# Two transformer layers on one core: ScalarE writes the causal mask ahead of the first attention scores and normalises rows

## The edit

The second matmul of `scores_first` goes for all groups but the very first. In its place ScalarE copies the mask into the PSUM bank, once the maxima of the group before have been read, and the scores are accumulated on it. ScalarE issues that copy behind the exponentials of the group two back. From the third sequence on ScalarE normalises the rows in place of VectorE, as x * rstd + shift, where the shift is -mean * rstd, formed by VectorE and GpSimd. The powers that give rstd for tiles 8 to 31 are taken in three pieces of 8 tiles within the first sequence in place of one of 24 behind it. Two of the first group's four key transfers are issued by ScalarE's queue.

```diff
+        SHIFT = sb("SHIFT", [P, TILES])
...
+        def spread_head(gr, j, par):
+            return (KQ[gr][32 * j + 8:32 * j + 32, :].bitcast(F32)
+                    .rearrange("p (n c) -> p n c", c=256)[:, j:5:4 - j, :],
+                    HL[par][32 * gr + 8 * j:32 * gr + 8 * j + 8, :].bitcast(F32))
... SyncE, spread(b, par)
-                    for j in range(4):
-                        sp.dma_start(KQ[gr][32 * j + 8:32 * j + 32, :].bitcast(F32)
-                                     .rearrange("p (n c) -> p n c", c=256)[:, j:5:4 - j, :],
-                                     HL[par][32 * gr + 8 * j:32 * gr + 8 * j + 8, :].bitcast(F32)).then_inc(km[gr], 16)
+                    for j in range(2 if begins(b) and gr == 0 else 4):
+                        sp.dma_start(*spread_head(gr, j, par)).then_inc(km[gr], 16)
... GpSimd, rstd_tiles(k, variances, cols)
+                if k > 0:
+                    pool.wait_ge(t_neg, 1)
+                    pool.wait_ge(t_rstd, k + 1)
+                    g.tensor_tensor(SHIFT[:, cols], SHIFT[:, cols], RS[:, cols], ALU.mult).then_inc(t_shift, 1)
... GpSimd, sequence(b, par, last)
                     causal_select(b, gr)
+                    if begins(b) and gr > 0:
+                        rstd_tiles(gr + 1, 2, slice(8 * gr, 8 * gr + 8))
...
             sequence(0, 0, False)
-            rstd_tiles(2, 2, slice(8, TILES))
... ScalarE
+            def norm_sequence(b):
+                act.wait_ge(t_tr, b)
+                act.wait_ge(t_shift, 1 if isinstance(b, int) and b < 4 else 4)
+                for t in range(2):
+                    at = 2 * b + t
+                    s.activation(OH2[:, t * 128:(t + 1) * 128], X[:, bass.ds(at * D, D)], ACT.Identity,
+                                 scale=RS[:, bass.ds(at, 1)], bias=SHIFT[:, bass.ds(at, 1)]).then_inc(t_norm, 1)
+
+            def mask_first(n):
+                act.wait_ge(s_max, 3 * n - 2)
+                s.activation(PS[:, 0:512].rearrange("p (j k) -> p j k", k=128),
+                             causal.unsqueeze(1).broadcast_to([P, 4, 128]), ACT.Copy).then_inc(first_mask, 1)
... ScalarE, sequence(b, par, first, last), in each step gr
                     exps(b, gr)
+                    if not last or gr < 2:
+                        mask_first(b * GROUPS + gr + 2)
+                    if gr == 1 and before(b + 2):
+                        norm_sequence(b + 2)
... ScalarE, behind tanh_out(7)
+            act.wait_ge(qk_hi, 2)
+            act.wait_ge(qk_lo, 2)
+            act.wait_ge(k_set, 5)
+            for j in (2, 3):
+                act.dma_start(*spread_head(0, j, 0)).then_inc(km[0], 16)
             split_sequence(1)
+            act.wait_ge(ld_cb, 16)
+            mask_first(1)
             sequence(0, 0, True, False)
... TensorE, scores_first(b, gr)
                 pe.wait_ge(km[gr], 64 * (b + 1))
-                if not begins(b) or gr > 0:
-                    pe.wait_ge(s_max, 3 * n - 2)
                 keys = KM[gr].rearrange("p (j k) -> p j k", k=256)
                 dst = PS[:, 0:512].rearrange("p (j k) -> p j k", k=128)
+                if not begins(b) or gr > 0:
+                    pe.wait_ge(first_mask, n)
+                    mm(dst, QS[gr][:, 0:128], keys[:, :, 0:128], start=False, stop=True, skip_group_check=True
+                       ).then_inc(s_mm, 1)
+                    return
                 mm(dst, QS[gr][:, 0:128], keys[:, :, 0:128], start=True, stop=True, skip_group_check=True)
                 mm(dst, ident_bf, causal.unsqueeze(1).broadcast_to([P, 4, 128]), start=False, stop=True,
                    skip_group_check=True).then_inc(s_mm, 1)
... VectorE, tile_variance(a, b)
+                if a > 0:
+                    v.tensor_scalar(SHIFT[:, a:b], MV[:, a:b], -1.0, None, ALU.mult).then_inc(t_neg, 1)
... VectorE, sequence(b, par, first, last), and around the first call
-                    if gr == 1 and before(b + 2):
-                        norm_sequence(b + 2)
...
-            dve.wait_ge(t_rstd, 2)
             sequence(0, 0, True, False)
-            dve.wait_ge(t_rstd, 3)
```

More of the change, by code:

```diff
@@ L209, in two_layers @@
             sem(n) for n in ("st_mm", "prob", "masked", "pv_mm", "u_cp", "u_tr", "u_rec", "o_norm"))
+        first_mask, t_neg, t_shift = (sem(n) for n in ("first_mask", "t_neg", "t_shift"))
         o_tr, o_cp, o_mm, x3_done = (sem(n) for n in ("o_tr", "o_cp", "o_mm", "x3_done"))
```

## What the kernel has to compute

```python
x = x + _L0_attn_ref(_layernorm(x, axis=-1), ...)
x = x + _L0_ffn_ref(_layernorm(x, axis=-1), ...)      # gated scan over the sequence
x = x + _L1_attn_ref(_layernorm(x, axis=-1), ...)     # the stage of the change
x = x + _L1_ffn_ref(_layernorm(x, axis=-1), ...)      # top 8 of 64 experts, and a shared one

def _L1_attn_ref(x, Wq, Wk, Wv, Wo):                  # 16 heads of 8, 256 positions
    q = split_heads(x @ Wq) + pos[None, None]
    k = split_heads(x @ Wk) + pos[None, None]
    v = split_heads(x @ Wv)
    scores = jnp.einsum('bhqd,bhkd->bhqk', q, k) * DIM_K ** (-0.5)
    scores = jnp.where(causal_mask[None, None], m_inf, scores)
    attn = jax.nn.softmax(scores, axis=-1)
    out = jnp.einsum('bhqk,bhkd->bhqd', attn, v)
    return out.transpose(0, 2, 1, 3).reshape(B, S, E) @ Wo
```

## Baseline

| | before |
|---|---|
| time, median of 3 | 962.07 us |
| time of the profiled execution, and its span | 960.82 us, 959.1 us |
| PE busy | 901.4 us (94%) |
| DVE busy | 779.4 us (81%) |
| ACT busy | 530.2 us (55%) |
| POOL busy | 568.9 us (59%) |

### One profiled run, no edit

How to read it: one execution, slowest core, us unless ns; L and a number is a source line. 1 busy time by engine, 2 the same in 40 slices (tenths; PEclk the granted TensorE clock), 3 DMA queues, 4 the chain that set the end, 5 groups by cost and what they waited for, 6 DMA issues and landing times.

```text
span 959.1 us, 19770 instructions
## 1 busy us (share of the span) xinstructions
PE 901.4 (94%) x5355; PEld 702.4 (73%) x5355; DVE 779.4 (81%) x1753; ACT 530.2 (55%) x878; POOL 568.9 (59%) x668
## 2 busy tenths in 40 slices
PE   3788779999999999999999999999999999999998
PEld 2566557777776777777777777777778778878886
DVE  5886868989889987988788788788788788888664
ACT  0344435655555557665565555555556556656554
POOL 6123555555545567766666667667657657657665
PEclk9999889999999999999999999999999999999999
DMA  9100223333333333333334434434434434434441
GB/s 349 73 0 1 42 35 51 48 50 47 50 46 46 48 48 77 110 111 129 131 111 126 131 112 130 130 108 132 130 107 135 129 104 136 134 98 143 137 130 58
DMA packets 65592, 93.76 MB, mean 98 GB/s; under 512 B 11088, under 2 KB 30672, under 8 KB 65264
## 3 DMA queue, kind: packets, MB, share of 16 engines
q1 hardware_dynamic: 65520, 92.99, 35.7%
HBM read 77.15 MB, written 3.15 MB: 84 GB/s over the span
## 4 chain that ended last, share of the span: by engine, by line
PE 62%; DVE 18%; issue 8%; POOL 5%; ACT 4%; DVEq 1%; DMA 1%; POOLq 0%; SPq 0%; ACTq 0%
DVE BUF L1760 5%; PE PS L830 4%; PE PS L831 4%; PE PS L832 4%; PE PS L990 4%; PE PT L832 4%; PE PT L830 4%; PE PT L831 4%; PE PB L1231 4%; PE PB L1232 4%; PE PB L1234 4%; PE PT L1013 3%; PE PB L1028 3%; PE PT L1015 2%; DVE BUF L1768 2%
## 5 line engine op out<-in xcount | busy, mean ns | idle before, releaser
L1760 DVE TENSOR_TENSOR BUF<-PS,CWB 128x512 f32<-128x512 f32 x256 | 175.1, 684 | 80.6 <-ACT PS L763 61.7
L763 ACT ACTIVATE PS<-PS 128x512 f32<-128x512 f32 x256 | 149.1, 582 | 92.7 <-PE PS L832 91.2
L1435 DVE TENSOR_REDUCE MX<-PS 128x2 f32<-128x512 f32 (+1 forms) x192 | 129.7, 685 | 19.0 <-PE PS L992 8.4
L1768 DVE TENSOR_TENSOR BUF<-BUF,PT 128x512 f32<-128x512 f32 x192 | 132.0, 688 | 9.8
L552 POOL TENSOR_TENSOR WL<-BUF,WH 128x512 fp32r<-128x512 f32 x64 | 82.9, 1295 | 62.8 <-ACT WH L773 62.5
L552 POOL TENSOR_TENSOR PRX<-BUF,PRX 128x512 fp32r<-128x512 f32 x64 | 82.9, 1296 | 51.7 <-ACT PRX L773 51.3
L830 PE MATMUL PS<-YHI,GUH 128*128 (+1 forms) x264 | 104.6, 396 | 7.7 <-DVE BUF L1768 7.3
L552 POOL TENSOR_TENSOR HID<-VP,HID 128x512 fp32r<-128x512 f32 x64 | 82.7, 1292 | 44.5 <-ACT HID L773 44.3
L671 ACT ACTIVATE BUF<-PT 128x1536 f32<-128x1536 f32 x64 | 92.9, 1452 | 27.6 <-PE PT L1015 27.3
L552 POOL TENSOR_TENSOR PRY<-BUF,PRY 128x512 fp32r<-128x512 f32 x64 | 83.0, 1297 | 36.8 <-ACT PRY L773 36.7
L831 PE MATMUL PS<-YLO,GUH 128*128 (+1 forms) x264 | 103.6, 392 | 0.0
(11 more groups left out here) (371 smaller groups left out, 2279.5 us busy)
## 6 DMA issues: line engine op xcount, KB each, us to landing
CWB<-CWD SPq DMA_DIRECT2D x512, 128.0 KB, 2.8
YLO<-HL SPq DMA_DIRECT2D x96, 48.0 KB
YLO<-YHI SPq DMA_DIRECT2D x96, 48.0 KB
GUW<-gu SPq DMA_DIRECT2D x1, 4224.0 KB, 16.0
WD<-wd SPq DMA_DIRECT2D x1, 2112.0 KB, 21.3
X<-x SPq DMA_DIRECT2D x4, 512.0 KB, 5.8
out<-X SPq DMA_DIRECT2D x8, 256.0 KB, 2.8
YHI<-HL SPq DMA_DIRECT2D x32, 48.0 KB
```

The lines of the kernel that those rows point to most:

```text
L763: s.activation(EG[u % 3], EG[u % 3], ACT.Silu).then_inc(e_silu, 1)
L1435: v.tensor_reduce(MX[:, col:col + 512 // k], PS[:, bank * 512:(bank + 1) * 512].rearrange("p (j k) -> p j k", k=k), AX.X, ALU.max).then_in ...
L1760: v.tensor_tensor(SIL[u % 2], EG[u % 3], CW[u % SLOTS], ALU.mult).then_inc(e_act, 1)
L1768: v.tensor_tensor(PRF[u % 4], SIL[u % 2], EU[u % 3], ALU.mult).then_inc(e_prod, 1)
```

## Measured

The edit cost 17.2% of the run time.

The changed kernel takes 1126.41 us (median of 4 runs, 1124.73 to 1129.52) against 961.87 us (median of 4): a ratio of 1.1716 (95% interval 1.1688 to 1.1744), 164.5 us slower.

What follows compares the result with a forecast made beforehand. TensorE, without slack in the attention steps, was taken to bound the kernel and now to wait for ScalarE's mask. 962 + 121 (serial chain) - 3 (gains) = 1080 us, range 1060 to 1100.

Steps and rivals of the forecast that it cites:

- the serial chain: In each attention step: exponentials 1.45 us, ScalarE's mask write 0.58, waking TensorE about 0.2; first scores 2.25 us late.
- each step grows by 1.95 us: Attention steps: first scores 2.25 us late, less 0.3 for the matmul saved; 62 masks behind an exponential, 121 us more.
- little comes back: VectorE's two normalisations a sequence save nothing; second queue 1 to 2 us, power in pieces about as much: 3 us.
- TensorE's clock holds: In the attention: clock expected to hold, as it was 1.00 with TensorE busy 35.49 of 40 us in a gappy stage.
- The strongest way to the other side: Mask in place when TensorE asks: only the matmul goes, 63 x 0.3 = 19 us, about 941 us; chance of faster 0.03.

## Looking back

### Why the prediction was wrong: the serial chain was right, the clock was not

The prediction was 1080 us, slower, with a range of 1060 to 1100; measured were 1126.41 us. The sign and the serial chain were right. What failed is the step that held TensorE's clock at its full level: the lower clock cost 63.5 us. The chain had been priced 11 us too high and the gains 6 us too low, so the two smaller errors hid 17 us of it, and the forecast was 46 us short.

**The main cause.** ScalarE writes the causal mask for the next first scores behind the exponentials of the present group, and TensorE wants that mask at the moment when these exponentials begin. So each attention step contains exponentials, mask write and scores one behind the other, and TensorE stands still for 1.79 to 1.88 us in 60 of its 63 waits for the mask. With only the order of these two ScalarE instructions exchanged, the kernel took 956.06 us in place of 1126.41. These waits in turn brought TensorE's granted clock down, to a mean of 0.84 over the attention: with the waits kept but most of each filled by matmuls whose results nobody uses, the kernel took 1062.91 us, so the clock is 63.5 us of the loss. ScalarE's total work, its write into the PSUM bank and the normalisation on ScalarE were all still in the kernel with the exchanged order; they are not the cause.

**Where the 164.5 us come from.** Three steps from run to run add up:

| kernel | us | step |
|---|---|---|
| before | 961.87 | |
| the change with the mask left to TensorE | 952.60 | -9.3: powers in pieces, and the rest |
| with the mask by ScalarE, TensorE's wait filled with matmuls | 1062.91 | +110.3: the serial chain at the full clock |
| the change as it was | 1126.41 | +63.5: the lower clock |

**Step: each step grows by 1.95 us.** Nearly right. The chain was put at 1.45 us of exponentials, 0.58 of mask and 0.2 of waking TensorE, 2.25 us with rounding, less 0.3 for the matmul saved. The 0.2 us rested on no row; the trace after shows 0.05. Measured were 1.35 + 0.60 + 0.05, since two neighbouring ScalarE instructions overlap by 0.10 us, so 2.0 us. The matmul is worth less, too: with the mask ahead of the exponentials the interval from step 1 to step 2 fell from 3.67 to 3.50 us. At the full clock the steps grew from 3.67 to 5.50 and from 4.17 to 6.00 us: 1.83 us. Over 62 steps, 110.3 us is 1.78 us each, as some steps had been longer before and grew less (one went from 4.24 to 5.50). So 121 us was 11 us too much.

**Step: little comes back.** Mis-sized. The prediction priced the powers in pieces and the second queue at 3 us together; the change without the mask part gains 9.3 us. In the kernel before, TensorE waited 6.16 us at the beginning of the second sequence for VectorE, which waited for one power over 24 tiles (4.20 us on GpSimd). In pieces of 8 tiles (1.67 us each) within the first sequence nobody waits for it. The prediction did not look at that wait. The second queue for the first keys did little: TensorE's wait for them went from 2.97 to 2.75 us in the changed kernel, and the first exponentials began no earlier (116.22 us against 115.84).

**Step: TensorE's clock holds.** This is the step that failed, and it alone takes the time out of the range: with the waits filled the kernel took 1062.91 us, which lies inside. The argument was a stage "with such gaps", the scan, in which the clock was 1.00. But TensorE was busy for 35.49 of 40 us there, 89%, and its longest waits were one of 1.49 us and two of 0.83 us. The prediction's own sum for the new attention step left TensorE idle for more than 2 us in each step of about 5.6 us, a good third. From 260 to 300 us the changed kernel was busy for 29.19 of 40 us, 73%, and was granted 0.86. The kernel before had a stretch of that kind, and it had lost clock as well (stretch, length, busy us of PE, PEld, DVE, ACT, POOL, granted clock, DMA share, GB/s):

```profile
100.00:130.00 30.00, 22.78 (x166) 15.56 (x165) 23.02 (x61) 12.77 (x18) 17.89 (x33) 0.89 0.36 53
```

22.78 of 30 us is 76%, at 0.89. The first scores there, behind their wait of 2.97 us for the keys, took 0.80 us, and later ones 0.48: the row from which the prediction read the wait already showed the lower clock. The busy share of a stretch is a warning, though, and no rule. From 30 to 40 us, in code that the change does not touch, the kernel before was busy for 6.27 of 10 us and was granted 1.00, the changed kernel for 7.67 of 10 us and was granted 0.83.

The clock has two levels, 2.4 and 1.2 GHz; a mean of 0.86 means that some steps ran partly at the lower one. They can be told apart: 38 of 63 step intervals took 1.4 to 1.6 us more than in the kernel whose wait was filled, and matmuls of 512 columns in them show up to 0.80 us where they show 0.50 at the full clock. That makes 58.8 of the 60.6 us by which the attention of the two kernels differs. When six more matmuls in each wait from the third group on kept TensorE at work, the first scores still waited for the mask, the granted clock over the attention went from 0.84 to 0.99, and the time fell by 63.5 us. The other engines had the same work in that run.

The Trainium skill, "TensorE: Matmul & The Clock Gate", section "A second HAM failure mode: psum-queue depth-cycling", describes short idle times between groups of matmuls that are frequent enough to make the clock oscillate between its two levels. The trace agrees: gaps of about 1.9 us, one in each step, and steps of two lengths.

**The strongest way to the other side** was put at 941 us, for a mask that is ready in time (by the prediction's own terms, 962 - 19 - 3, it is 940). With the mask written ahead of the exponentials, so that it was in place when TensorE asked for it, the kernel took 956.06 us. Of the 19 us priced for 63 matmuls nothing is seen: with the mask left to TensorE the kernel is 3.5 us faster still. Steps 1 to 2 gain 0.17 us each, but in the first step of each sequence ScalarE has the split of the next keys (1.14 us), the mask (0.59 us) and the exponentials one behind the other, and the interval that ends in it grew from 4.30 to 4.55 us; the first sequence was slower as well, 5.05 against 3.26 us in its step from 1 to 2, during which the granted clock was only 0.57.

### What to carry to other kernels

When work is moved to an engine because it has idle time, look at the place in its program order where it lands, and at what stands ahead of it: here 0.60 us of work a step, on an engine that was idle for 45% of the time, cost 174 us because it stood behind an instruction that waits for the consumer's last matmul, 110 us of it as waiting and 63.5 us by TensorE's clock. It cost 3.5 us when it stood in front. When a forecast puts a new wait into TensorE's loop, work out how idle the new step leaves TensorE and how long each wait is, and look at the granted clock behind waits as long in the same trace; the scan with its 89% was no witness for a step with 73%. As the clock can differ between two runs of the same code, give its fall a price and a chance of its own. Matmuls put into the wait show afterwards how much of a loss is the clock. And read a change of several parts part by part: here one part gained 9 us, hidden under a loss of 174.

### What the runs showed of the hardware that I had not expected

- A repeated idle time of TensorE of only 1.8 to 1.9 us in a step of 5.5 to 6 us brought the clock down in 38 of 63 steps; such a step was about 1.5 us longer, so the clock added more than half of what the waits themselves cost (63.5 on top of 110.3 us).
- 372 matmuls of 512 columns whose results nobody uses made the kernel 63.5 us faster, by holding the clock. It was still 110 us slower than the one without the wait.
- Two neighbouring instructions of ScalarE overlap in the records by 0.10 us (the exponentials start at 282.56 and take 1.45 us, the mask starts at 283.91).
- GpSimd's power took 1.04 us for 4 columns, 1.67 us for 8 and 4.20 us for 24, so each piece of 8 costs about a quarter of a microsecond more than its share of 24, which did not matter since nothing waited for it.
